# The closing stage of a two-layer graph network: mish by Exp, Ln and Tanh, row statistics combined once

### Which function is being tuned?

```python
def _rgcn_bn_mish(x, W, root, bias, gamma, beta, edge_index, edge_type):
    ...
    out = agg + x @ root + bias                      # [6250, 128]
    mu = jnp.mean(out, axis=0)
    var = jnp.var(out, axis=0)
    out = (out - mu) * jax.lax.rsqrt(var + EPS) * gamma + beta
    return out * jnp.tanh(jax.nn.softplus(out))      # mish
...
x = _layernorm(x + _L0_gnn_ref(x, edge_weight1, edge_index, ...), axis=-1)
x = _layernorm(x + _L1_gnn_ref(x, edge_index, edge_type_8, ...), axis=-1)
```

### What was edited?

Mish is computed as z·tanh(ln(1 + e)), with e = min(exp(z), exp(20)). Exp, Ln and Tanh run on ScalarE in place over 7 pieces of 896 columns: Exp of a piece, then Ln of the piece before; then all Tanh passes. An Exp of one column stands ahead of the wait for the batch affine. VectorE works out z and the cap. GpSimd makes one product for each group. TensorE turns the product back to rows, VectorE adds it from PSUM to `x1` and takes `bn_stats` of each block into one array; the halves that `bn_stats` gives are combined for all blocks at once at the end. All loops of the stage, the store's too, are written out. The blocks are normalised 29 on VectorE and 20 on ScalarE. The working memory lies in `win_mem`, `cnt` and `far0`, whose earlier contents are done with.

```diff
+        def on_vector(G, k):
+            return G.tail or k in (0, 2) or (k == 1 and G.g % 3 == 1)
@@ GpSimd
-            def cap_z(G):
-                ...
-                nc.gpsimd.tensor_scalar(cap[:, b, 0:nb, :], zb[:, b, 0:nb, :], EXP_CAP, None, ALU.min).then_inc(f_cap.sem, 1)
-            def products(G):
-                ...
-                nc.gpsimd.tensor_tensor(ez[:, b, 0:nb, :], ez[:, b, 0:nb, :], cap[:, b, 0:nb, :], ALU.mult).then_inc(f_t.sem, 1)
-                ...
-                nc.gpsimd.tensor_tensor(mish_out[:, b, 0:nb, :], zb[:, b, 0:nb, :], ez[:, b, 0:nb, :], ALU.mult).then_inc(f_m.sem, 1)
-            skewed(pool, cap_z, products)
+            for G in FINAL:
+                pool.wait_ge(f_z, chunks_for(G))
+                pool.wait_ge(f_t, chunks_for(G))
+                nc.gpsimd.tensor_tensor(group_cols(bent, G), group_cols(scaled, G), group_cols(bent, G), ALU.mult).then_inc(f_m, 1)
@@ TensorE
             def turn_back(G):
                 b, nb = G.b, G.nb
+                pe.wait_ge(f_m, G.g + 1)
                 pe.wait_ge(f_y.sem, f_y.after(G.g - 2))
-                nc.tensor.matmul(bank[b][:, 0:nb * P], ident[:, :], x1[:, bass.ds(G.g * GB, nb), :], start=True, stop=False)
-                pe.wait_ge(f_m.sem, f_m.after(G.g))
                 for k in range(nb):
-                    ins = nc.tensor.matmul(bank[b][:, k * P:(k + 1) * P], mish_out[:, b, k, :], ident[:, :], start=False, stop=(k == nb - 1))
+                    ins = nc.tensor.transpose(bank[b][:, k * P:(k + 1) * P], group_cols(bent, G)[:, k * P:(k + 1) * P], ident[:, :])
                 ins.then_inc(f_tr.sem, 1)
@@ ScalarE
+            nc.scalar.activation(sd[:, 0:1], vare[:, 0:1], ACT.Exp)
             act.wait_ge(s_aff, 1)
-            def exponential(G): ...
-            def divisor(G): ...
-            def keep_rows(G): ...
-            skewed(act, exponential, keep_rows, 2)
+            def exponential(i):
+                nc.scalar.activation(chunk(bent, i), chunk(agg, i), ACT.Exp, bias=baff[:, 4:5], scale=baff[:, 3:4]).then_inc(f_e, 1)
+            def softplus(i):
+                act.wait_ge(f_c, i + 1)
+                nc.scalar.activation(chunk(bent, i), chunk(bent, i), ACT.Ln, bias=1.0).then_inc(f_l, 1)
+            exponential(0)
+            for i in range(1, CHUNKS):
+                exponential(i)
+                softplus(i - 1)
+            softplus(CHUNKS - 1)
+            for i in range(CHUNKS):
+                act.wait_ge(f_l, i + 1)
+                nc.scalar.activation(chunk(bent, i), chunk(bent, i), ACT.Tanh).then_inc(f_t, 1)
@@ VectorE
-            def numerator(G): ...
-            def invert(G): ...
-            def row_statistics(G): ...
-            skewed(dve, numerator, row_statistics, 2)
+            dve.wait_ge(s_aff, 1)
+            for i in range(CHUNKS):
+                v.tensor_scalar(chunk(scaled, i), chunk(agg, i), baff[:, 3:4], baff[:, 4:5], ALU.mult, ALU.add).then_inc(f_z, 1)
+                dve.wait_ge(f_e, i + 1)
+                v.tensor_scalar(chunk(bent, i), chunk(bent, i), math.exp(EXP_CAP), None, ALU.min).then_inc(f_c, 1)
+            def add_rows(G):
+                n = G.g * GB
+                dve.wait_ge(f_tr.sem, f_tr.after(G.g))
+                v.tensor_tensor(x1[:, n:n + G.nb, :], x1[:, n:n + G.nb, :],
+                                bank[G.b][:, 0:G.nb * P].rearrange("p (k c) -> p k c", c=C), ALU.add).then_inc(f_y.sem, 1)
             def row_statistics(G):
                 dve.wait_ge(f_y.sem, f_y.after(G.g))
+                for k in range(G.nb):
+                    ins = v.bn_stats(st_all[:, G.g * GB + k, :], x1[:, G.g * GB + k, :])
+                ins.then_inc(s_fst, 1)
+            add_rows(FINAL[0])
+            for g in range(GROUPS):
+                add_rows(FINAL[g + 1])
+                row_statistics(FINAL[g])
+            row_statistics(FINAL[GROUPS])
+            dve.wait_ge(s_fst, GROUPS + 1)
+            (six small operations on [128, 49] give row_mean and row_var; Sqrt on ScalarE; reciprocal and shift)
```

More of the change, by code:

```diff
@@ L10 @@
+import math
 from contextlib import ExitStack
@@ L162, in bass_gnn @@
         inv3 = inv_win[:, :, 0, :, :]
-        zb, ez, cap = pre, onehot[:, 0:2, :, :], msg
-        mish_out = hs[:, 0:2, :].rearrange("p b (k c) -> p b k c", c=C)
+        bent = win_mem[:, BLOCKS * C:2 * BLOCKS * C]
+        scaled = win_mem[:, 2 * BLOCKS * C:3 * BLOCKS * C]
         bst = sb("bst", [P, NST, 6])
@@ L168, in bass_gnn @@
         baff = sb("baff", [P, 6])
-        mvall = sb("mvall", [P, BLOCKS, 2])
-        sdall = far0[:, 0:3 * BLOCKS].rearrange("p (k q) -> p k q", k=3)
+        st_all = cnt[:, :, :].rearrange("p a b -> p (a b)")[:, 0:BLOCKS * 6].rearrange("p (q s) -> p q s", s=6)
+        row_stat = far0[:, 0:8 * BLOCKS].rearrange("p (k q) -> p k q", k=8)
+        half_sum, half_diff, half_m2, row_mean, row_var, row_sd, row_rstd, row_shift = (row_stat[:, k, :] for k in range(8))
         s_wab, s_wup = sem("message_weights_loaded"), sem("update_weights_loaded")
@@ L219, in bass_gnn @@
         s_bv, s_bsd, s_aff = sem("batch_variance_ready"), sem("batch_deviation_ready"), sem("batch_affine_ready")
-        f_z, f_cap, f_exp, f_u, f_d, f_r, f_t, f_m, f_tr, f_y = (Stage(sem(n)) for n in (
-            "final_z_ready", "final_capped", "final_exp_ready", "final_u_ready", "final_divisor_ready", "final_reciprocal_ready",
-            "final_ratio_ready", "final_mish_ready", "final_rows_ready", "final_rows_kept"))
+        f_tr, f_y = (Stage(sem(n)) for n in ("final_rows_turned", "final_rows_added"))
+        f_e, f_c, f_l, f_t, f_z, f_m = (sem(f"final_{n}") for n in (
+            "exp_ready", "exp_capped", "softplus_ready", "tanh_ready", "scaled_ready", "mish_ready"))
+        c_row = sem("chain_row_statistics")
+        s_fst = sem("final_statistics_taken")
         s_fv, s_fsd = sem("final_variances_ready"), sem("final_deviations_ready")
@@ L244, in __init__, with chunk, group_cols, chunks_for @@
                 self.nb = 1 if self.tail else GB
+        FINAL = [Group(g // 2, g % 2) for g in range(GROUPS + 1)]
+        CHUNK = 7 * C
+        CHUNKS = BLOCKS * C // CHUNK
+        assert CHUNKS * CHUNK == BLOCKS * C
+        def chunk(mem, i):
+            return mem[:, i * CHUNK:(i + 1) * CHUNK]
+        def group_cols(mem, G):
+            return mem[:, G.g * GB * P:(G.g * GB + G.nb) * P]
+        def chunks_for(G):
+            return -(-(G.g * GB + G.nb) * P // CHUNK)
+        def on_vector(G, k):
+            return G.tail or k in (0, 2) or (k == 1 and G.g % 3 == 1)
         def groups(eng, step):
@@ L401, in store @@
                     sp.dma_start(out_groups[:, bass.ds(G.g * GB, GB), :], x1[:, bass.ds(G.g * GB, GB), :]).then_inc(f_o, 16)
-            groups(sp, store)
+            for G in FINAL:
+                store(G)
             sp.wait_ge(f_o, 16 * (GROUPS + 1))
@@ L481, in _ @@
             gather(1, rel_rows)
-            def cap_z(G):
[L484 to L487, removed]
-                nc.gpsimd.tensor_scalar(cap[:, b, 0:nb, :], zb[:, b, 0:nb, :], EXP_CAP, None, ALU.min).then_inc(f_cap.sem, 1)
-            def products(G):
-                b, nb = G.b, G.nb
-                pool.wait_ge(f_r.sem, f_r.after(G.g))
-                nc.gpsimd.tensor_tensor(ez[:, b, 0:nb, :], ez[:, b, 0:nb, :], cap[:, b, 0:nb, :], ALU.mult).then_inc(f_t.sem, 1)
-                pool.wait_ge(f_t.sem, f_t.after(G.g))
-                pool.wait_ge(f_tr.sem, f_tr.after(G.g - 2))
-                nc.gpsimd.tensor_tensor(mish_out[:, b, 0:nb, :], zb[:, b, 0:nb, :], ez[:, b, 0:nb, :], ALU.mult).then_inc(f_m.sem, 1)
-            start_credits(pool, f_cap, f_t, f_m)
-            skewed(pool, cap_z, products)
+            for G in FINAL:
+                pool.wait_ge(f_z, chunks_for(G))
+                pool.wait_ge(f_t, chunks_for(G))
+                nc.gpsimd.tensor_tensor(group_cols(bent, G), group_cols(scaled, G), group_cols(bent, G), ALU.mult).then_inc(f_m, 1)
         @block.tensor
@@ L681, in turn_back @@
                 b, nb = G.b, G.nb
+                pe.wait_ge(f_m, G.g + 1)
                 pe.wait_ge(f_y.sem, f_y.after(G.g - 2))
-                nc.tensor.matmul(bank[b][:, 0:nb * P], ident[:, :], x1[:, bass.ds(G.g * GB, nb), :], start=True, stop=False)
-                pe.wait_ge(f_m.sem, f_m.after(G.g))
                 for k in range(nb):
-                    ins = nc.tensor.matmul(bank[b][:, k * P:(k + 1) * P], mish_out[:, b, k, :], ident[:, :], start=False, stop=(k == nb - 1))
+                    ins = nc.tensor.transpose(bank[b][:, k * P:(k + 1) * P], group_cols(bent, G)[:, k * P:(k + 1) * P], ident[:, :])
                 ins.then_inc(f_tr.sem, 1)
             pe.wait_ge(l_done[1], 1)
-            groups(pe, turn_back)
+            for G in FINAL:
+                turn_back(G)
         @block.scalar
@@ L697, in _ @@
                 nc.scalar.copy(d[:, 512:COLS], bank[2 * k + 1][:, 0:COLS - 512]).then_inc(s_ecp, 1)
```

(47 more changed lines are left out.)

### What does the profiler show before the change?

The page is one execution under the profiler, slowest core; times in us unless marked ns, Lnnn a source line. Parts: engine busy times, 40 slices in busy tenths (PEclk is TensorE's granted clock), DMA queues, the critical chain, the costliest instruction groups (busy, mean ns, idle before and its releaser), DMA issues.

```text
span 2457.4 us, 46571 instructions
## 1 busy us (share of the span) xinstructions
PE 1594.1 (65%) x11024; PEld 1378.9 (56%) x11025; DVE 1205.5 (49%) x4791; ACT 782.9 (32%) x1763; POOL 1684.6 (69%) x1760
## 2 busy tenths in 40 slices
PE   5288787878777878787994554555555555555533
PEld 4287776777676767676444454544444545445422
DVE  5366565656565656565663232323232333333377
ACT  2022222222222222222563333333343333333334
POOL 3667777777777777775007777777777777777744
PEclk9687888878898878887996666666565656665656
DMA  4612222222222222223772222112122221222101
GB/s 132 135 53 59 65 58 65 58 65 58 65 58 65 58 65 58 64 63 73 264 277 62 52 52 52 52 52 52 52 52 53 52 53 52 52 52 52 52 2 52
DMA packets 126163, 172.68 MB, mean 70 GB/s; under 512 B 42404, under 2 KB 92464, under 8 KB 126144
## 3 DMA queue, kind: packets, MB, share of 16 engines
q0 software_dynamic: 54240, 112.37, 17.6%
q1 hardware_dynamic: 71904, 60.10, 7.9%
HBM read 128.04 MB, written 39.05 MB: 68 GB/s over the span
## 4 chain that ended last, share of the span: by engine, by line
POOL 45%; issue 20%; PE 15%; DVE 7%; DMA 7%; ACT 2%; DVEq 2%; POOLq 1%; SPq 0%; ACTq 0%
POOL rows L459 44%; DMA rows<-src_rows,idx_stage 4%; PE bank L595 4%; PE bank L667 4%; PE bank L599 2%; PE bank L565 2%; PE bank L577 2%; DVE pre L941 1%; DMA rows<-rel_rows,idx_stage 1%; DMA win_mem<-win_mem 1%; DVE onehot L929 1%; DVE pre L951 1%; ACT msg L743 1%; ACT msg L739 1%; PE bank L648 1%
## 5 line engine op out<-in xcount | busy, mean ns | idle before, releaser
L459 POOL DMA_INDIRECT rows<-src_rows,idx_stage x832 | 799.6, 961 | 267.8 <-issue 236.7
L595 PE MATMUL bank<-onehot,msg 128*128 128x128 f32 x3328 | 645.7, 354 | 507.4 <-ACT msg L743 419.3
L459 POOL DMA_INDIRECT rows<-rel_rows,idx_stage x832 | 788.2, 947 | 262.4 <-issue 262.1
L595 PEld LDWEIGHTS bank<-onehot,msg 128*128 128x128 f32 x3328 | 557.0, 253 | 538.6 <-ACT msg L743 442.9
L968 DVE TENSOR_TENSOR agg<-agg,bank 128x128 f32 x416 | 119.2, 287 | 778.2 <-PE bank L595 644.8
L565 PE MATMUL bank<-ident,onehot 128*128 128x128 f32 x1664 | 350.8, 357 | 209.1 <-DVE types L930 152.9
L743 ACT ACTIVATE msg<-rows,edge_w 128x128 f32<-128x128 f32 x832 | 265.5, 390 | 453.4 <-DMA rows<-rel_rows,idx_stage 410.3
L929 DVE TENSOR_SCALAR onehot<-node_iota,rel 128x128 f32<-128x128 f32 x1664 | 379.0, 301 | 30.8 <-issue 30.7
L565 PEld LDWEIGHTS bank<-ident,onehot 128*128 128x128 f32 x1664 | 260.5, 186 | 236.4 <-issue 187.2
L731 ACT CAST onehot_t<-bank 128x512 bf16<-128x512 f32 x416 | 242.8, 584 | 456.0 <-PE bank L565 424.2
L941 DVE SCALAR_TENSOR_TENSOR pre<-w_dist,dist,rows 128x128 f32<-128x128 f32 x832 | 236.8, 346 | 250.5 <-DMA rows<-src_rows,idx_stage 250.5
(11 more groups left out here) (153 smaller groups left out, 994.1 us busy)
## 6 DMA issues: line engine op xcount, KB each, us to landing
rel_rows<-hs SPq DMA_DIRECT2D x49, 512.0 KB, 2.7
rows<-src_rows,idx_stage POOLq DMA_INDIRECT x832
rows<-rel_rows,idx_stage POOLq DMA_INDIRECT x832, 2.5
upd_rows<-hs SPq DMA_DIRECT2D x26, 256.0 KB
rows<-in_x_dram SPq DMA_DIRECT2D x24, 256.0 KB, 2.9
rows<-upd_rows SPq DMA_DIRECT2D x12, 512.0 KB, 4.3
hs<-in_x_dram SPq DMA_DIRECT2D x26, 128.0 KB
src_rows<-rows POOLq DMA_DIRECT2D x12, 256.0 KB, 2.7
```

The lines of the kernel that those rows point to most:

```text
L459: nc.gpsimd.indirect_dma_start(rows[:, s, j, :], None, table, bass.IndirectOffsetOnAxis(ap=idx_stage[:, s // HALF, c:c + 1], axis=0),).the ...
L595: ins = nc.tensor.matmul(bank[4 + b][:, 0:P], msg[:, b, j, :], onehot[:, s % 4, j, :], start=(j == 0), stop=(j == QT - 1))
```

### How fast was the old version?

| what | value |
| --- | --- |
| time, median of 3 runs | 2457.93 us |
| the profiled execution's span | 2457.4 us |
| PE (TensorE matmul) busy | 1594.1 us, 65% |
| DVE (VectorE) busy | 1205.5 us, 49% |
| ACT (ScalarE) busy | 782.9 us, 32% |
| POOL (GpSimd) busy | 1684.6 us, 69% |
| moved by DMA | 172.68 MB, mean 70 GB/s |

### What did the forecast say?

The prediction took a ring through four engines to bound the 87.4 us closing loop. Passes, table loads, first Tanh, products, last sums and row factors made 43 us, plus 15.3 us of stores: 2412 us, range 2402 to 2428.

### Faster or slower?

The edit saved 1.4% of the run time.

The kernel after takes 2424.72 us (median of 4 runs, 2423.74 to 2425.52), the kernel before beside it 2459.05 us; the ratio is 0.9859, 95% interval 0.9845 to 0.9873. That is 34.3 us less. The profiled execution spans 2423.1 us, against 2457.4 before, so its difference is the one that was timed.

What follows compares the result with a forecast made beforehand.

Steps and rivals of the forecast that it cites:

- the case with the loads: Closing stage: Exp and Ln share no table, so alternating costs 11 loads of 1283 ns, 14 us, giving 2426 us; one in five.
- the likeliest case: Closing stage: Exp and Ln share a table, with 1 us for an early load; the end moves from 2457.4 to about 2411.7 us.
- a ring set it: Old closing loop: a ring through four engines, with only two groups under way, set the rate of 6.7 us a group.
- 43 us, row factors included: Closing stage after the batch affine, before the stores: what stays on the path takes 43 us in place of 87.4.
- The passes: ScalarE, closing stage: 14 Exp and Ln passes over 896 columns, each at most 1.06 us, together 14 us.
- Products, sums and statistics behind the first Tanh: After the first Tanh: GpSimd's 13 products at 1.55 us, 20 us; then 3 us for last transposes, sum and statistics.
- Row factors and stores: End of the kernel: row factors take 2.5 us; the stores stay at 15.3 us.
- Straight-line code: Written-out closing stage: some 50 group steps each stall 0.74 us for code; 51 us against 46 saved, with the loads 2463 us.
- The forecast of 58.3 us from the affine to the end: Batch affine at 2353.4 us to the end: 43 us of stage work and 15.3 us of stores, ending about 2411.7 us.

### Why was the prediction right, and which step of it failed?

The main cause of the 34.3 us: the rewritten stage takes both limits of the old loop away at once (lifted alone in the kernel before, the two gave 26.5 us), and two of GpSimd's three operations with them; 14 us of that gain go back into table loads. The loop took 87.4 us; its successor takes 51.9 us. The time lies within the stated range because the range took in the case with the loads; the likeliest case, 2412 us, did not come.

- **Both limits.** The old loop was held first by VectorE, busy 18.9 of 20 us, and right behind it by a ring of GpSimd's cap and two products and ScalarE's z through two buffers. With the reciprocals alone replaced by a cheap operation the kernel before was 11.0 us faster, with z written a group ahead alone 2.8 us, with both 26.5 us. The late row statistics alone gave 7 us. The new form of mish drops the reciprocal and opens the ring in one (z has a place for every column, and so has the tile in which Exp, Ln and Tanh work in place). It also goes past the next limit: with both lifted GpSimd's three operations filled 18.95 of 20 us, and the new kernel leaves it one product a group, 15.2 us in all against 54.4 us of work in the old loop. What that part and the late statistics are worth within the change was not run apart.

- **The table loads: the step that failed.** The prediction's likeliest case had Exp and Ln in one table, one chance in five against it. The compiled program loaded a table at each of eleven changes, 1283 ns each, 14.1 us. The prediction had priced eleven loads at 14 us, 2426 us in all, against 2424.72 measured, but for two functions without a common table. They have one, and the loads came all the same; that the price fits owes nothing to the reason given for it. With all Exp passes put ahead of all Ln passes the kernel took 2410.64 us; with Exp and Ln still alternating, but from a table that holds both, 2409.22 us. Those two are what the forecast of 2412 us described. The mistake was to take a table that could serve both for one that would be loaded.

- **The old loop's rate: misread too.** The prediction said that a ring set it, through all eight operations of a group on four engines. VectorE set it, and the ring behind it is the shorter one told above. The busy time of VectorE had been there to be read. The sum did not hang on this, since it took the whole loop away. It set its 43 us, row factors included, against 87.4 us without them; like for like that is 88.7 us, and the end of 2411.7 us was reckoned with the right one.

- **The passes.** Forecast 14 us for Exp and Ln together; without the loads, 28.7 - 14.1 = 14.6 us. This term held.

- **Products, sums and statistics behind the first Tanh.** Forecast 20 us for GpSimd's 13 products and 3 us for the rest; measured 20.2 us for all. GpSimd's product took 1.21 us and not 1.55, and the pace was VectorE's, 1.37 us a group for the addition and the statistics. The forecast had GpSimd set the pace here; the term is 3 us too high.

- **Row factors and stores.** Forecast 2.5 and 15.3 us; measured 2.4 and 15.2.

- **Straight-line code.** The prediction feared 0.74 us a group step for code. After the change the path holds one such stretch of ScalarE's sequencer, 0.39 us in the normalising, where it was 0.74 us before. That code is what it waited for is not shown.

The forecast of 58.3 us from the affine to the end came out at 69.5: 14.1 more for the loads, 0.6 more for the passes, 2.8 less behind the Tanh, and some tenths less in the other terms.

### What carries over to other kernels?

A loop over several engines can have two limits close together, one full engine and one ring through too few buffers; then each experiment that lifts one of them gives a small number, and only lifting both shows what the loop was worth. Look for both in the profile before pricing a part: an engine busy for nearly all of a window, and a circle of waits whose pieces add up to nearly the same period. And where activation functions alternate, read from the trace which loads the program really makes: put all passes of one function together, or name the table that serves both.

### What did the runs show of the hardware?

A small operation of VectorE cost five times its time beside a product on GpSimd. The copy of a group's mean and variance (8 columns) took 819 ns on average in the kernel before, and 171 ns where the reciprocals were replaced by a cheap operation and the copy fell outside GpSimd's products. The timeline of the kernel before shows what stretched it:

```profile
2382.37 1.26 POOL L497 TENSOR_TENSOR hs<-pre,onehot 128x512 f32<-128x512 f32 x1
2382.73 0.93 DVE L1107 TENSOR_SCALAR mvall<-mv 128x8 f32 x1 [0.15 <-DVE mv L1015]
```

The copy starts inside GpSimd's product and ends at 2383.66 us, 0.03 us after it (2382.37 + 1.26 = 2383.63). The Trainium skill, "SBUF — State Buffer", section "Who interferes with whom", tells of a port pair that the two engines share: where VectorE works in a mode that takes both ports, the engine that issues first holds the pair for its whole instruction. These rows agree with it; that the copy ran in such a mode no row shows. Beside GpSimd's cap the copy was held for less: with z written a group ahead and the reciprocals replaced it took 0.38 us (2388.33 to 2388.71), and the cap beside it went on from 2388.08 to 2389.64 us, so there it did not wait for the whole instruction.

This may be where part of the late statistics' gain went. With the statistics combined at the end and nothing else changed, the kernel before gained 7 us where the work taken from VectorE was 14 to 15. The copy is gone there, and VectorE's numerator, an operation with two inputs, met GpSimd's product instead, in that run's groups by line:

```profile
L1094 DVE SCALAR_TENSOR_TENSOR onehot<-onehot 128x512 f32<-128x512 f32 (+1 forms) x13 | 15.2, 1171 | 9.7 <-ACT onehot L811 9.7
```

It took 8.9 us, 685 ns each, in the kernel before: 6.3 us more. The ring is the other candidate, since that run's period of 5.95 us a group (four groups, from the reciprocal at 2375.75 to the one at 2399.53 us) lies close above the 5.74 us of the ring where the reciprocals were replaced. How the two share the missing 7 to 8 us was not separated.

A table load cost its 1.28 us and the overlap of the passes beside it: ten loads less gave 14.1 us in the stage, 1.4 us each.
